# Weighted sums of attention values: one weight load for the high and low weights, in six PSUM banks

### What does this kernel compute?

```python
w = jax.nn.softmax(mag, axis=-1)                      # (batch, 8 heads, 4, 4)
out_r = jnp.einsum('bhnm,bhmd->bhnd', w, vr)          # weighted sums of the values
out_i = jnp.einsum('bhnm,bhmd->bhnd', w, vi)
attn_r = out_r @ Wo_r.T + bo_r                        # projection
attn_i = out_i @ Wo_i.T + bo_i
```

### What does the change do?

The high and the low block matrices become one buffer, so that the high values, loaded once, meet both in one product of 256 columns; high x high goes to the left half of a bank's columns and high x low to the right half. The product of the low values (128 columns) is added to the right half. A bank now holds two heads, and six banks serve in turn: the two of before and the four of the projection. A sum is complete when its two halves are added: ScalarE copies the left half as `oc_hi`, VectorE subtracts that from the left half and then adds the right half in a second pass. Evictions go by pairs of heads, and a bank is waited for by its pair.

```diff
-    blk_hi, blk_lo = sb("blk_hi", [P, 2, HEADS, P], F32R), sb("blk_lo", [P, 2, HEADS, P], F32R)
+    blk = sb("blk", [P, 2, 2, HEADS, P], F32R)
+    PAIRS = HEADS // 2
+    sum_banks = [*pv_acc, *o_acc[0], *o_acc[1]]
+    def pair_count(tile, g, i):
+        return (tile * GROUPS + g) * PAIRS + i + 1
+    def bank(g, i):
+        return sum_banks[(g * PAIRS + i) % len(sum_banks)]
+    def parts(g, i):
+        return [bank(g, i)[:, c * 2 * P:(c + 1) * 2 * P].rearrange("p (h n b) -> p h n b", h=2, n=N) for c in range(2)]
...
             def weigh(tile, g):                                      # ScalarE
-                act.wait_ge(pv_done, pv_count(tile, g))
...
-                for i in range(2):
-                    act.activation(heads(oc_hi, i, g), pv_acc[i][:, :].rearrange("p (h n b) -> p h n b", h=4, n=N), ACT.Copy
-                                   ).then_inc(oc_hi_out, 1)
+                for i in range(PAIRS):
+                    act.wait_ge(pv_done, pair_count(tile, g, i))
+                    act.activation(heads(oc_hi, i, g), parts(g, i)[0], ACT.Copy).then_inc(oc_hi_out, 1)
...
                 for h in range(HEADS):                               # TensorE
-                    if h % 4 == 0 and c > 1:
-                        pe.wait_ge(oc_lo_out, (c - 2) * 2 + h // 4 + 1)
-                    out = pv_acc[h // 4][:, h % 4 * P:(h % 4 + 1) * P]
+                    i = h // 2
+                    if h % 2 == 0 and g * PAIRS + i >= len(sum_banks):
+                        pe.wait_ge(oc_lo_out, pair_count(tile, g, i) - len(sum_banks))
+                    elif h % 2 == 0 and i == 2 and tile > 0:
+                        pe.wait_ge(a_lo_out, o_count(tile - 1, DK - 1, 1))
+                    out = bank(g, i)[:, :].rearrange("p (c h f) -> p c h f", c=2, h=2)[:, :, h % 2, :]
                     x_hi, x_lo = [v[:, g % 2, h].rearrange("p t f -> p (t f)") for v in (val_hi, val_lo)]
-                    y_hi, y_lo = blk_hi[:, g % 2, h, :], blk_lo[:, g % 2, h, :]
-                    pe.matmul(out, x_hi, y_hi, start=True, stop=False)
-                    pe.matmul(out, x_hi, y_lo, start=False, stop=False)
-                    mm = pe.matmul(out, x_lo, y_hi, start=False, stop=True)
-                mm.then_inc(pv_done, 1)
+                    pe.matmul(out, x_hi, blk[:, :, g % 2, h, :], start=True, stop=False)
+                    mm = pe.matmul(out[:, 1, :], x_lo, blk[:, 0, g % 2, h, :], start=False, stop=True)
+                    if h % 2 == 1:
+                        mm.then_inc(pv_done, 1)
...
             def project(tile):                                       # TensorE
+                pe.wait_ge(oc_lo_out, pair_count(tile, GROUPS - 1, PAIRS - 1))
                 if tile == 0:
                     bias()
-                pe.wait_ge(oc_lo_out, pv_count(tile, GROUPS - 1) * 2)
...
             def weigh(tile, g):                                      # VectorE
-                c = pv_count(tile, g)
-                for i in range(2):
-                    dve.wait_ge(oc_hi_out, (c - 1) * 2 + i + 1)
-                    dve.tensor_tensor(heads(oc_lo, i, g), pv_acc[i][:, :].rearrange("p (h n b) -> p h n b", h=4, n=N),
-                                      heads(oc_hi, i, g).bitcast(F32), ALU.subtract).then_inc(oc_lo_out, 1)
+                for i in range(PAIRS):
+                    lo = heads(oc_lo, i, g)
+                    dve.wait_ge(oc_hi_out, pair_count(tile, g, i))
+                    dve.tensor_tensor(lo, parts(g, i)[0], heads(oc_hi, i, g).bitcast(F32), ALU.subtract).then_inc(oc_rest, 1)
+                    if i % 2 == 1:
+                        for i_ in (i - 1, i):
+                            lo = heads(oc_lo, i_, g)
+                            dve.wait_ge(oc_rest, pair_count(tile, g, i_))
+                            dve.tensor_tensor(lo, parts(g, i_)[1], lo.bitcast(F32), ALU.add).then_inc(oc_lo_out, 1)
```

More of the change, by code:

```diff
@@ L719, in value_stage @@
     pv_done, oc_hi_out, oc_lo_out = sem("pv_done"), sem("oc_hi_out"), sem("oc_lo_out")
+    oc_rest = sem("oc_rest")
     bias_acc, bias_done = sem("bias_acc"), sem("bias_done")
@@ L724, in value_stage @@
     next_w_in = [sem("next_w_in0"), sem("next_w_in1")]
-    next_hi, next_lo, next_a_in = sem("next_hi"), sem("next_lo"), sem("next_a_in")
+    next_hi, next_a_in = sem("next_hi"), sem("next_a_in")
     o_done, a_hi_out, a_lo_out = sem("wo_done"), sem("a_hi_out"), sem("a_lo_out")
@@ L746, in o_count @@
         return (tile * DK + j) * 2 + t + 1
+    def pair_count(tile, g, i):
[4 more added lines that the diff above has]
+        return [bank(g, i)[:, c * 2 * P:(c + 1) * 2 * P].rearrange("p (h n b) -> p h n b", h=2, n=N) for c in range(2)]
     def heads(x, i, g):
-        return x[:, i * 4:(i + 1) * 4, :].rearrange("p h (n b) -> p h n b", n=N)[:, :, :, g * G:(g + 1) * G]
+        return x[:, i * 2:(i + 1) * 2, :].rearrange("p h (n b) -> p h n b", n=N)[:, :, :, g * G:(g + 1) * G]
     def order(values, weigh, split, project, late=lambda: None):
@@ L896, in values @@
                 if pv_count(tile, g) > 2:
-                    act.wait_ge(pv_done, pv_count(tile, g) - 2)
+                    act.wait_ge(pv_done, PAIRS * (pv_count(tile, g) - 2))
                 act.activation(val_hi[:, g % 2, :, t, :], v_acc[t][:, :].rearrange("p (h f) -> p h f", h=HEADS), ACT.Copy
@@ L947, in spread @@
                 if pv_count(tile, g) > 2:
-                    pool.wait_ge(pv_done, pv_count(tile, g) - 2)
-                for blk, cell in ((blk_hi, wc_hi), (blk_lo, wc_lo)):
+                    pool.wait_ge(pv_done, PAIRS * (pv_count(tile, g) - 2))
+                for c, cell in ((0, wc_hi), (1, wc_lo)):
                     x = cell[:, tile % 2, :, g * HEADS:(g + 1) * HEADS].bitcast(F32).rearrange("p n h -> p h n")
-                    ins = pool.tensor_tensor(blk[:, g % 2].rearrange("p h (n b) -> p h n b", n=N),
+                    ins = pool.tensor_tensor(blk[:, c, g % 2].rearrange("p h (n b) -> p h n b", n=N),
                                              x.unsqueeze(3).broadcast_to([P, HEADS, N, G]),
@@ L1097, in project @@
                         dve.wait_ge(next_hi, j)
-                        dve.tensor_tensor(v_lo[:, j - 1], s_raw[:, j - 1], v_hi[:, j - 1].bitcast(F32), ALU.subtract
-                                          ).then_inc(next_lo, 1)
+                        dve.tensor_tensor(v_lo[:, j - 1], s_raw[:, j - 1], v_hi[:, j - 1].bitcast(F32), ALU.subtract)
             split_w(0)
```

### What did one profiled run look like?

One profiled execution on the slowest core, in us unless ns is written; L12 is line 12 of the kernel. 1 busy time (PEld: TensorE's weight loads), 2 busy tenths in 40 slices (PEclk: granted clock), 3 DMA queues, 4 the chain that ended last, 5 costly groups with the idle time before them and its releaser, 6 DMA issues. The chain is left out here.

```text
span 3147.2 us, 39115 instructions
## 1 busy us (share of the span) xinstructions
PE 2994.3 (95%) x15288; PEld 2462.2 (78%) x15288; DVE 1302.7 (41%) x1780; ACT 1071.2 (34%) x1503; POOL 1045.5 (33%) x499
## 2 busy tenths in 40 slices
PE   8999999999899999999979999969999989999887
PEld 7787788878678778888768888858888878887765
DVE  2104343200110434420056666552443337999842
ACT  2112233211211223222133323232333336788831
POOL 4444444443444444444333333243343400000000
PEclk9999999999899999999989999989999989999998
DMA  4232223343323322333330110032544352333520
GB/s 168 97 105 95 94 93 120 119 154 107 126 99 100 100 93 92 117 118 114 112 135 29 42 42 30 2 110 89 199 166 159 139 187 94 120 108 116 196 67 14
DMA packets 131968, 335.62 MB, mean 107 GB/s; under 512 B 16130, under 2 KB 66306, under 8 KB 120580
## 3 DMA queue, kind: packets, MB, share of 16 engines
q1 hardware_dynamic: 121828, 283.51, 26.3%
q0 software_dynamic: 10016, 50.40, 4.7%
HBM read 264.14 MB, written 69.73 MB: 106 GB/s over the span
## 5 line engine op out<-in xcount | busy, mean ns | idle before, releaser
L244 POOL TENSOR_TENSOR w_lo<-raw,w_hi 128x1024 fp32r<-128x1024 f32 x272 | 658.5, 2421 | 890.4 <-ACT w_hi L208 890.4
L208 ACT ACTIVATE w_hi<-raw 128x1024 fp32r<-128x1024 f32 x272 | 288.6, 1061 | 1162.2 <-PE acc L279 1131.5
L277 PE MATMUL acc<-w_hi,a_hi 128*128 128x512 f32 x1152 | 457.4, 397 | 35.0 <-DVE a_lo L306 24.3
L278 PE MATMUL acc<-w_lo,a_hi 128*128 128x512 f32 x1152 | 450.7, 391 | 0.0
L279 PE MATMUL acc<-w_hi,a_lo 128*128 128x512 f32 x1152 | 450.7, 391 | 0.0
L277 PEld LDWEIGHTS acc<-w_hi,a_hi 128*128 128x128 f32 x1152 | 217.6, 189 | 90.9 <-issue 24.8
L279 PEld LDWEIGHTS acc<-w_hi,a_lo 128*128 128x128 f32 x1152 | 217.5, 189 | 46.5
L278 PEld LDWEIGHTS acc<-w_lo,a_hi 128*128 128x128 f32 x1152 | 217.8, 189 | 43.4
L575 PE MATMUL qk_acc<-s_hi,qk_hi 128*128 128x512 f32 x512 | 205.5, 401 | 23.3 <-POOL s_lo L542 19.8
L277 PE MATMUL acc<-b_hi,w_hi 128*128 128x512 f32 x512 | 203.1, 397 | 1.8 <-DVE hid_i L353 1.8
L277 PE MATMUL acc<-a_hi,w_hi 128*128 128x512 f32 x512 | 200.0, 391 | 3.5 <-POOL w_lo L244 3.5
(11 more groups left out here) (283 smaller groups left out, 6457.5 us busy)
## 6 DMA issues: line engine op xcount, KB each, us to landing
raw<-enc_w SPq DMA_DIRECT2D x272, 512.0 KB, 3.5
s_raw<-s_t SPq DMA_DIRECT2D x32, 1024.0 KB, 7.5
a_t<-a_out SPq DMA_DIRECT2D x64, 512.0 KB, 4.6
a_in_sb_shared<-a_t POOLq DMA_DIRECT2D x32, 1024.0 KB, 5.1
late_w<-piece SPq DMA_DIRECT2D x18, 512.0 KB, 5.2
hid_r<-x_t SPq DMA_DIRECT2D x8, 1024.0 KB, 9.8
s_t<-hid_r SPq DMA_DIRECT2D x32, 256.0 KB, 3.6
s_t<-hid_i SPq DMA_DIRECT2D x32, 256.0 KB, 3.8
```

Source lines behind the costliest of these rows:

```text
L208: act.activation(w_hi[:, u % 2], raw[:, u % 2], ACT.Copy).then_inc(w_hi_done, 1)
L244: pool.tensor_tensor(w_lo[:, u % 2], raw[:, u % 2], w_hi[:, u % 2], ALU.subtract).then_inc(raw_free, 1)
L277: pe.matmul(acc[t][:, :], s_hi, m_hi, start=(k == 0), stop=False)
L278: pe.matmul(acc[t][:, :], s_hi, m_lo, start=False, stop=False)
```

### How fast was the old version?

| what | value |
|---|---|
| median of 3 runs | 3141.7 us (3141.03 to 3147.87) |
| the profiled execution | 3148.88 us, span 3147.2 us |
| TensorE busy over the span | 2994.3 us (95%) |
| VectorE, ScalarE, GpSimd busy | 1302.7, 1071.2, 1045.5 us |
| weighted-sum products, first and last start | 2094.5 and 2527.0 us, 3 x 256 products |
| TensorE busy in each 50 us from 2150 to 2500 us | 49.66 to 50.00 us, granted clock 1.00 |
| VectorE busy in the same windows | 16.99 to 22.28 us |
| TensorE idle before a weighted sum, until `oc_lo` is out | 3.8 us in all, 8 times |

### Did it help?

The edit hardly moved the run time (-0.32%).

| | before | after |
|---|---|---|
| median of 9 runs each | 3142.03 us (3139.3 to 3147.87) | 3132.99 us (3130.83 to 3135.8) |
| ratio, 95% interval | | 0.9968 [0.9958, 0.9978] |
| the profiled execution | 3148.88 us | 3131.29 us |

The change makes the kernel 9.0 us faster, where 19 were forecast. The profiled execution of before was a long one for its kernel: the two profiles lie 17.6 us apart, and half of that is the difference between executions.

The account below looks back on a forecast made before the run. TensorE was taken to bound the stage; 28 us less of its beats, partly returned by VectorE's added passes, left 15 us in seven tiles and about 4 in the last: 19 us, so 3122 us, range 3111 to 3136.

Parts of the forecast that it names:

- The cause of the gain: Weighted sums on TensorE: short products are paced by weight loads; one of three beats goes from 256 heads, 28 us.
- The later tiles: Last two groups of a tile: VectorE's added passes leave 0.4 us of 1.8; a tile saves 2.2 us.
- The last tile: Last tile of the value stage: VectorE splits no next tile there, so it saves about 4 us.
- the 15 us that seven tiles were to save: All tiles but the last: 2.2 us saved in each, 15 us in seven.

### Why was the prediction right in direction and twice too large?

The kernel became 9.0 us faster (ratio 0.9968, interval 0.9958 to 0.9978): inside the stated range, but half of the 19 us forecast. The weighted sums take 26.8 us less on TensorE, but VectorE's added passes take most of that back: TensorE now waits for VectorE 19.2 us in the value stage, where it waited 8.4, and runs at the lower clock for longer.

**The cause of the gain** is as predicted: a weighted sum was paced by its weight loads, and one of three is gone. A group of eight heads went from 2.63 to 1.79 us on TensorE, which over 32 groups is 26.8 us. That the loads set the pace is read from the traces and wasn't tried apart: the loads start 0.11 to 0.12 us apart with either kernel, whether 128 or 256 columns follow. The 0.11 us between two products of 128 columns agrees with the Trainium skill, page "TensorE: Matmul & The Clock Gate", section "LDWEIGHTS (loading the stationary operand)": a load takes its column count over 1.2 in ns, by which 128 columns come to an estimated 107 ns.

**The cause of the loss** is the added work on VectorE, and this is shown: with the second VectorE pass alone left out (the right halves not added) the kernel took 3113.1 us, 19.9 less than the changed kernel, and TensorE's waits for the sums fell from 9.6 to 0.9 us. So neither the new products nor the use of six banks in turn kept the gain small.

**The later tiles were sized rightly.** Forecast: eight passes of 0.33 us per group, the projection 0.4 us earlier than before over the last two groups, 2.2 us saved per tile. Measured: passes 0.33 us apart; 6.04 us from VectorE's first pass on the third group's sums to the projection (2293.41 to 2299.45), where it was 6.41 (2298.72 to 2305.13); and from projection to projection 53.88 us (2245.57 to 2299.45) instead of 56.07 (2244.80 to 2300.87), 2.2 us saved; the projection waits 0.94 us. The last tile was forecast at 4 us and saved 4.4 (31.57 to 27.13).

**The step that failed** is the 15 us that seven tiles were to save, which took the first tile for one like the others. It isn't: there VectorE must split the projection's weights between the sums of the first group and the next value evictions. The 2.7 us of sums come ahead of these eight splits, and because TensorE finishes its groups earlier, GpSimd's spreading falls onto them: three splits take 2.45 us instead of 0.68, where in the kernel before one did. A value product waits 5.65 us for VectorE, where the kernel before, traced a second time, shows 1.11, and the clock falls. The first tile with its projection took 85.0 us instead of 76.9 (59.9 + 25.1 against 52.8 + 24.1): 8.1 us lost, where 2.2 were to be saved. The longer wait is 4.5 us of what was lost there, and the slower products behind it 2.4; some 3 us more come of a later stretch at the lower clock, which the first trace of the kernel before has at the same length, so they can't be charged to the change. That these 10.3 us are as much as the gap between 19 and 9 is in part chance: the sixth tile lost 4 us besides (below), and this was offset by the last tile and the last projection, which gave 2.1 us more than forecast (1.7 of it in the last projection, where the clock stayed high), and by some 2 us outside the stage whose cause stays open. With GpSimd's pass held back until the weights were split, and nothing else changed, that wait was 0.36 us and the kernel took 3126.3 us, 6.7 us less than the changed one; this edit also moved an overlap and made a new wait of 1.9 us, so the figure isn't the price of the overlap alone.

The Trainium skill would have warned of it: the page "GPSIMD Engine Reference", section "1. Specifications", says that GpSimd's SBUF interfaces are shared with VectorE, with contention where a VectorE instruction has two SBUF inputs. The traces agree: the stretched splits read both operands from SBUF (0.68 to 2.45 us). The passes on the sums, which read one operand from PSUM, kept their 0.33 us beside GpSimd.

**A smaller miss** lies in the sixth tile. ScalarE waits there 5.0 us for a piece of late weights (2.6 in the second trace of the kernel before), both value evictions stand behind it, and a value product waits 1.84 us for VectorE; soon after it products come 0.43 us apart, at the lower clock. That tile with its projection took 57.6 us (2353.35 to 2410.98) instead of 53.9. The wait came in the changed kernel and in each of its three variants (the second VectorE pass left out, GpSimd's pass held back, and both; 1.4 to 1.8 us). This load is issued only when the two stores before it have landed, and these took 6.1 and 6.4 us instead of 5.1 and 5.0; why they took longer wasn't tried and stays open.

**The clock** added to the first tile. Granted clock, last but two of the columns (window, its length, busy us of five engines with instruction counts, clock, share of DMA, GB/s), after:

```profile
2100.00:2120.00 20.00, 14.47 (x65) 12.10 (x66) 16.05 (x23) 7.35 (x12) 9.91 (x7) 0.83 0.02 2
2120.00:2145.00 25.00, 24.07 (x143) 21.30 (x143) 5.40 (x15) 2.62 (x5) 6.13 (x4) 0.73 0.00 1
```

and the kernel before, second trace:

```profile
2100.00:2120.00 20.00, 18.56 (x118) 16.30 (x117) 14.88 (x19) 10.31 (x16) 15.08 (x9) 1.00 0.02 2
2120.00:2145.00 25.00, 25.00 (x182) 23.00 (x182) 3.74 (x7) 3.64 (x7) 4.56 (x3) 0.86 0.00 1
```

and its first trace, which shows 0.73 in the second window without the change:

```profile
2120.00:2145.00 25.00, 25.00 (x153) 22.59 (x154) 3.26 (x6) 2.96 (x5) 5.76 (x3) 0.73 0.00 1
```

After the wait of 5.65 us TensorE ran at the lower of its two levels (1.2 and 2.4 GHz): products of 512 columns came 0.42 us apart instead of 0.23 for the first twelve, so the 24 products of that stretch took 7.95 us instead of 5.57.

### What carries over to other kernels?

When a change takes beats from a full TensorE and pays with passes on an engine that is 40% busy, place the passes tile by tile: an engine with room on average can have none between one group and the next, and here 40% on VectorE left a wait of 0.94 us at each later projection. Treat the first tile, which carries the one-off work, as a case of its own. And where VectorE reads two operands from SBUF, look which GpSimd pass will run beside it once TensorE gets faster.

### What did the runs show of the hardware that was not expected?

- A VectorE subtraction of 512 columns with both operands in SBUF takes 0.68 us alone and 2.44 to 2.48 us beside a GpSimd pass of 2.0 to 2.4 us; one of 2048 columns took 3.88 instead of 2.28 us. Each of these 512-column passes ended 0.54 to 0.56 us after GpSimd's pass did, as if it had stood still until then; no run tried that. Subtractions with one operand in PSUM weren't stretched.
- In the changed kernel a wait of 1.84 or 5.65 us was followed by products at half rate, but after a wait of 3.06 us ahead of the last projection, one of 1.64 us in the first tile and those of 0.94 us the products went on 0.23 us apart. So the length of a wait alone doesn't tell what the clock does behind it.
- The same kernel, profiled twice, differed by 7.7 us in one stage (486.4 and 478.7 us) at the same work, nearly as much as the change is worth.
